# Reordering one step of a software-pipelined transformer loop on TensorE, so that its 64-row products stand in two stretches instead of four

### Which function is being tuned?

```python
# x: (4, 1024, 128); HEADS = 16, DIM_HEAD = 64, WINDOW = 32, DIM_INNER = 341
def attn_layer(x, Wqkv, qs, ksc, Wo):
    q, k, v = heads_of(x @ Wqkv)                    # 3 x 1024 columns
    q, k = l2norm(q) * qs, l2norm(k) * ksc
    q = q * cos * scale + rotate_half(q) * sin * scale
    k = k * cos / scale + rotate_half(k) * sin / scale
    out = local_attention(q, k, v)                  # own window and the one before
    return out @ Wo

def ffn_layer(x, g, bln, W1, b1, W2, b2):
    xn = layer_norm(x) * g + bln
    a, gate = split(xn @ W1 + b1)
    return a * gelu(gate) @ W2 + b2

for i in range(6):
    x = attn_layer(shift_tokens(x), Wqkv[i], q_scale[i], k_scale[i], Wo[i]) + x
    x = ffn_layer(shift_tokens(x), ln_g[i], ln_b[i], W1[i], b1[i], W2[i], b2[i]) + x
```

### What was edited?

The steps of all five engine programs are put in another order, and stages move from one step to another: the score stage of a tile runs in step n + 2 instead of n + 1, attention times values in n + 3, `Wo` in n + 4, the gate and hidden products in n + 5 and the `W2` product in n + 6. TensorE's order in a step (64-row work in capitals):

| | order in a step |
|---|---|
| before | queries, ATTN TRANSPOSES, W2, Q TRANSPOSES, keys, Wo, K TRANSPOSES, gate, PROB TRANSPOSES, MASK, SCORES, ATTENTION, centring, values, hidden, variance |
| after | Wo, PROB TRANSPOSES, Q TRANSPOSES, W2, gate, K TRANSPOSES, ATTENTION, MASK, SCORES, ATTN TRANSPOSES, centring, queries, hidden, variance, keys, values |

Matmuls and their shapes stay. Regions are assigned anew (queries and q transposes and attention in R0, keys and scores in R4, the rest in R2), GpSimd starts a tile's q rotation in step n instead of n + 1, with a second copy of its scaled table, and ScalarE, VectorE and the DMA queue follow in new orders of their own (left out here).

```diff
-        scaled_tables = sb("scaled_tables", [P, 4 * DH])
+        scaled_tables = sb("scaled_tables", [P, 2, 4 * DH])
...
+        def table(slot, i):
...
+                if here(n - 4, l):
+                    pe.wait_ge(wo_in, loaded(n - 4))
+                    free(l, ("activations_made", n - 6))
+                    wait(pe, "attn_in_sbuf", n - 4, l)
+                    for p in range(PAIRS):
+                        mm = pe.matmul(b6[:, 384:512], wo[:, p * DIM:(p + 1) * DIM], attn_out_t[:, p, :],
+                                       start=(p == 0), stop=(p == PAIRS - 1))
+                    mm.then_inc(s["attn_projected"], 1)
...
+                if here(n - 3, l):
+                    free(l, ("values_in_sbuf", n - 1), ("variance_logged", n - 5), ("attn_in_sbuf", n - 4))
+                    wait(pe, "exps_made", n - 3, l)
+                    transposes(R2, probs[:, :, :, :].rearrange("p c a k -> p (c a k)"), "probs_transposed")
+                if here(n - 2, l):
+                    free(l, ("q_normed", n - 1), ("attn_normed", n - 4))
+                    wait(pe, "q_rotated", n - 2, l)
+                    transposes(R0, rotated_q, "q_transposed")
...
+                if here(n - 6, l):
+                    pe.wait_ge(w2_in, loaded(n - 6))
+                    wait(pe, "activations_made", n - 6, l)
                     for c in range(HC):
                         mm = pe.matmul(b7[:, 384:512], w2[:, c * DIM:(c + 1) * DIM], activated[:, c, :],
                                        start=(c == 0), stop=(c == HC - 1))
                     mm.then_inc(s["ffn_projected"], 1)
...
+                if here(n - 5, l):
+                    pe.wait_ge(s["w1_in"], loaded(n - 5))
+                    if not here(n - 6, l):
+                        wait(pe, "mid_normed", n - 5, l)
+                    free(l, ("mid_added", n - 4), ("activations_made", n - 6))
...
+                        mm = pe.matmul(b6[:, c * P:(c + 1) * P], w1_now[:, (HC + c) * P:(HC + c + 1) * P], normed_mid[:, :],
                                        start=True, stop=True)
                     mm.then_inc(s["gate_made"], 1)
...
+                    wait(pe, "k_rotated", n - 2, l)
+                    free(l, ("probs_in_sbuf", n - 3), ("values_in_sbuf", n - 1))
+                    transposes(R2, rotated_k, "k_transposed")
...
+                    free(l, ("q_in_sbuf", n - 2), ("q_normed", n - 1), ("attn_normed", n - 4))
                     pe.sem_inc(s["attn_issued"], 1)
...
+                                mm = pe.matmul(R0[t, o:o + DH], probs_t[q, p, t], values_ring[q, b, p * DH:(p + 1) * DH],
...
                     mm.then_inc(s["attn_made"], 1)
+                if here(n - 2, l):
+                    mask = mask_now[:, :] if par == 0 else maskb[:, 2 * HS:3 * HS]
+                    free(l, ("k_normed", n - 1), ("maxima_subtracted", n - 3))
...
+                    wait(pe, "k_in_sbuf", n - 2, l)
...
+                        pe.matmul(R4[:, a * HS:(a + 1) * HS], spreadb[q, :], mask[q, :], start=True, stop=False, skip_group_check=True)
...
+                    mm.then_inc(s["scores_made"], 1)
                 if here(n - 3, l):
...
+                    wait(pe, "attn_normed", n - 3, l)
+                    transposes(R2, attn_out, "attn_transposed")
+                if here(n - 4, l):
...
+                    wait(pe, "mid_added", n - 4, l)
+                    pe.matmul(b7[:, 0:P], center[:, :], MS[:, :, bass.ds(window(n - 4) * WIN, WIN)],
                               start=True, stop=True).then_inc(s["mid_centred"], 1)
                 if here(n, l):
...
+                    pe.wait_ge(wqkv_in, loaded(n))
+                    wait(pe, "x_copied", n, l)
...
+                    project(n, par, 0, R0, "queries_made")
+                if here(n - 5, l):
+                    wait(pe, "gelu_made", n - 5, l)
...
                     mm.then_inc(s["hidden_made"], 1)
...
+                if here(n - 4, l):
+                    free(l, ("attn_in_sbuf", n - 3), ("variance_logged", n - 5))
+                    wait(pe, "mid_squared", n - 4, l)
+                    pe.matmul(R2[:, 0:P], ones[:, :], centred_squares[:, :], start=True, stop=True).then_inc(s["variance_made"], 1)
+                if here(n, l):
+                    free(l, ("maxima_subtracted", n - 2), ("k_normed", n - 1))
+                    project(n, par, 1, R4, "keys_made")
+                    free(l, ("variance_logged", n - 4), ("attn_in_sbuf", n - 3), ("k_in_sbuf", n - 2), ("values_in_sbuf", n - 1))
+                    project(n, par, 2, R2, "values_made")
...
-                t = n - 1
-                if here(t, l):
-                    w = window(t)
...
+                t, tp = n - 1, 1 - par
                 if here(n, l):
+                    wait(pool, "values_made", n - 2, l)
                     pool.wait_ge(s["x_ready"], n + 1)
-                    wait(pool, "values_made", n - 2, l)
                     pool.tensor_copy(tokens(x_tile[:, par, :]), XS[:, :, bass.ds(window(n) * WIN, WIN)]).then_inc(s["x_copied"], 1)
                 if here(t, l):
-                    wait(pool, "tables_scaled", t, l)
-                    wait(pool, "q_normed", t, l)
-                    wait(pool, "q_transposed", t - 1, l)
-                    pool.tensor_tensor(Q4(rotated_q[:, :]), swapped(normed_q[:, :]), table(1), ALU.mult).then_inc(s["q_sin"], 1)
-                    wait(pool, "q_sin", t, l)
-                    pool.tensor_tensor(Q4(normed_q[:, :]), Q4(normed_q[:, :]), table(0), ALU.mult).then_inc(s["q_cos"], 1)
                     wait(pool, "k_transposed", t - 1, l)
                     wait(pool, "k_normed", t, l)
-                    pool.tensor_tensor(Q4(rotated_k[:, :]), swapped(normed_k[:, :]), table(3), ALU.mult).then_inc(s["k_sin"], 1)
+                    pool.tensor_tensor(Q4(rotated_k[:, :]), swapped(normed_k[:, :]), table(tp, 3), ALU.mult).then_inc(s["k_sin"], 1)
                     wait(pool, "q_cos", t, l)
                     pool.tensor_tensor(rotated_q[:, :], rotated_q[:, :], normed_q[:, :], ALU.add).then_inc(s["q_rotated"], 1)
                     wait(pool, "k_sin", t, l)
-                    pool.tensor_tensor(Q4(normed_k[:, :]), Q4(normed_k[:, :]), table(2), ALU.mult).then_inc(s["k_cos"], 1)
+                    pool.tensor_tensor(Q4(normed_k[:, :]), Q4(normed_k[:, :]), table(tp, 2), ALU.mult).then_inc(s["k_cos"], 1)
+                if here(n, l):
+                    w = window(n)
+                    pool.tensor_tensor(scaled_tables[:, par, :].rearrange("p (c s d) -> p c s d", s=2, d=HALF),
+                                       qf[:, bass.ds(layer(n) * (4 * DH), 4 * DH)].rearrange("p (c s d) -> p c s d", s=2, d=HALF),
+                                       tab[:, bass.ds(w * (4 * HALF), 4 * HALF)].rearrange("p (c d) -> p c d", d=HALF)
+                                       .unsqueeze(2).to_broadcast([P, 4, 2, HALF]), ALU.mult).then_inc(s["tables_scaled"], 1)
+                if here(t, l):
                     wait(pool, "k_cos", t, l)
                     pool.tensor_tensor(rotated_k[:, :], rotated_k[:, :], normed_k[:, :], ALU.add).then_inc(s["k_rotated"], 1)
+                if here(n, l):
+                    wait(pool, "tables_scaled", n, l)
+                    wait(pool, "q_transposed", n - 1, l)
+                    wait(pool, "q_normed", n, l)
+                    pool.tensor_tensor(Q4(rotated_q[:, :]), swapped(normed_q[:, :]), table(par, 1), ALU.mult).then_inc(s["q_sin"], 1)
+                    wait(pool, "q_sin", n, l)
+                    pool.tensor_tensor(Q4(normed_q[:, :]), Q4(normed_q[:, :]), table(par, 0), ALU.mult).then_inc(s["q_cos"], 1)
...
```

More of the change, by code:

```diff
@@ L455, in stream @@
         banks = lambda t: t.rearrange("p (r c k) -> p r c k", r=2, c=PAIRS)
-        def table(i):
-            return scaled_tables[:, i * DH:(i + 1) * DH].rearrange("p (s d) -> p s d", s=2).unsqueeze(1).to_broadcast([P, HEADS, 2, HALF])
+        def table(slot, i):
+            return scaled_tables[:, slot, i * DH:(i + 1) * DH].rearrange("p (s d) -> p s d", s=2).unsqueeze(1).to_broadcast([P, HEADS, 2, HALF])
         def drive(eng, body):
@@ L511, in transposes, with free @@
                 mm.then_inc(s[sig], 1)
-            def body(n, par, l=None):
[L514 to L520, removed]
-                if here(n - 3, l):
-                    wait(pe, "attn_normed", n - 3, l)
-                    if here(n - 1, l):
-                        wait(pe, "values_in_sbuf", n - 1, l)
-                    else:
[L526 to L530, removed]
+            def free(l, *users):
+                for name, t in users:
+                    if here(t, l):
+                        wait(pe, name, t, l)
+                        return
@@ new lines, in body @@
+            def body(n, par, l=None):
+                if here(n - 4, l):
[6 more added lines that the diff above has]
+                    mm.then_inc(s["attn_projected"], 1)
+                if here(n - 3, l):
```

(205 more changed lines are left out.)

44 lines of the change are left out of this document (3 added, 41 removed).

### What did one profiled run look like?

The page is one execution under the profiler, slowest core; times in us unless marked ns, Lnnn a source line. Parts: engine busy times, 40 slices in busy tenths (PEclk is TensorE's granted clock), DMA queues, the critical chain, the costliest instruction groups (busy, mean ns, idle before and its releaser), DMA issues. The chain is left out here.

```text
span 3497.0 us, 176070 instructions
## 1 busy us (share of the span) xinstructions
PE 3236.5 (93%) x74420; PEld 2378.0 (68%) x74420; DVE 2647.3 (76%) x4384; ACT 2637.5 (75%) x4213; POOL 2958.1 (85%) x1733
## 2 busy tenths in 40 slices
PE   4761799999999999999999999999999999999994
PEld 2541467777777777777777777777777777777773
DVE  6565577777777777777777777777777777777776
ACT  4542478888888888888888888888888888888873
POOL 1311789999999999999999999999999999999991
PEclk9565799999999999999999999999999999999996
DMA  0004111111211111211111211111211112111111
GB/s 27 2 10 155 39 32 35 31 36 30 76 30 36 32 34 41 65 36 30 36 30 44 63 35 32 34 34 47 61 30 36 30 36 53 35 33 33 35 32 55
DMA packets 97447, 139.95 MB, mean 40 GB/s; under 512 B 31984, under 2 KB 41584, under 8 KB 96112
## 3 DMA queue, kind: packets, MB, share of 16 engines
q1 hardware_dynamic: 91680, 133.70, 15.2%
q10 hardware_dynamic: 5712, 5.49, 0.5%
HBM read 30.82 MB, written 4.19 MB: 10 GB/s over the span
## 5 line engine op out<-in xcount | busy, mean ns | idle before, releaser
L498 PE MATMUL R<-wqkv,xt 128*128 (+1 forms) x2304 | 1113.0, 606 | 12.8 <-POOL xt L806 6.6
L498 PEld LDWEIGHTS R<-wqkv,xt 128*128 128x128 f32 x2304 | 394.8, 191 | 310.6 <-issue 283.8
L811 POOL TENSOR_TENSOR rotated_q<-normed_q,scaled_tables 128x1024 f32<-128x1024 f32 x192 | 454.1, 2365 | 142.5 <-issue 120.9
L813 POOL TENSOR_TENSOR normed_q<-normed_q,scaled_tables 128x1024 f32<-128x1024 f32 x192 | 455.1, 2370 | 15.1
L822 POOL TENSOR_TENSOR rotated_k<-rotated_k,normed_k 128x1024 f32<-128x1024 f32 x192 | 453.1, 2360 | 15.1
L818 POOL TENSOR_TENSOR rotated_q<-rotated_q,normed_q 128x1024 f32<-128x1024 f32 x192 | 454.6, 2368 | 0.0
L820 POOL TENSOR_TENSOR normed_k<-normed_k,scaled_tables 128x1024 f32<-128x1024 f32 x192 | 454.4, 2367 | 0.0
L816 POOL TENSOR_TENSOR rotated_k<-normed_k,scaled_tables 128x1024 f32<-128x1024 f32 x192 | 452.9, 2359 | 0.0
L551 PEld LDWEIGHTS b<-attn_out_t,wo 128*128 128x128 f32 x3072 | 374.2, 192 | 90.9 <-issue 90.9
L551 PE MATMUL b<-attn_out_t,wo 128*128 128x128 f32 x3072 | 375.2, 275 | 0.3 <-issue 0.3
L698 ACT ACTIVATE attn_out_t<-R 128x1024 f32<-128x1024 f32 x192 | 196.6, 1024 | 211.4 <-PE R L510 211.4
(11 more groups left out here) (278 smaller groups left out, 6872.6 us busy)
## 6 DMA issues: line engine op xcount, KB each, us to landing
values_ring<-values_raw SPq DMA_DIRECT2D x1536, 64.0 KB, 2.0
wqkv<-in_Wqkv SPq DMA_DIRECT2D x6, 1536.0 KB, 6.8
wo<-in_Wo SPq DMA_DIRECT2D x6, 512.0 KB, 4.0
keys_t<-in_zeros SPq DMA_DIRECT2D x5, 512.0 KB, 4.1
w<-in_W ACTq DMA_DIRECT2D x1, 2304.0 KB, 13.5
Y<-in_hidden SPq DMA_DIRECT2D x1, 2048.0 KB, 7.2
memory_res<-in_hidden SPq DMA_DIRECT2D x8, 256.0 KB, 2.9
x_mid<-Y SPq DMA_DIRECT2D x8, 256.0 KB, 2.0
```

The lines of the kernel that those rows point to most:

```text
L498: mm = pe.matmul(region[:, 512 * h:512 * h + 512], x_tile[:, par, :], wf[:, bass.ds(o, 512)], start=True, stop=True)
L811: pool.tensor_tensor(Q4(rotated_q[:, :]), swapped(normed_q[:, :]), table(1), ALU.mult).then_inc(s["q_sin"], 1)
L813: pool.tensor_tensor(Q4(normed_q[:, :]), Q4(normed_q[:, :]), table(0), ALU.mult).then_inc(s["q_cos"], 1)
```

### What were the times without the change?

| What | Value |
|---|---|
| median of the timed runs | 3498.61 us (3497.6 to 3499.65) |
| profiled execution | 3498.83 us, its span 3497.0 us |
| TensorE (PE) busy | 3236.5 us, 93% of the span |
| GpSimd (POOL) busy | 2958.1 us, 85% |
| VectorE (DVE) busy | 2647.3 us, 76% |
| ScalarE (ACT) busy | 2637.5 us, 75% |
| granted TensorE clock | 0.9 or more in nearly every slice of the loop |

### What happened to the run time?

New time over old: 0.9953, so close to no change.

The changed kernel takes 3482.45 us as the median of six runs, and the kernel before 3498.11 us beside it: a ratio of 0.9953, with a 95% interval of 0.9939 to 0.9968. It is faster by 0.5%, where 2.3% was forecast (3419 us). The span of the profiled execution went from 3497.0 to 3478.0 us.

A forecast was written before the change was run, and what follows sets the result against it. The prediction took TensorE to bound the kernel, with GpSimd next in line. From 3499 us it took 90 for shorter steps and added 10 for the deeper pipeline: 3419 us, range 3395 to 3465.

The forecast's parts named there:

- TensorE sets the pace: In the loop: TensorE's groups follow with no idle time, 15.77 us a step, 3028 of 3499 us over 192 tiles.
- going from four stretches of 64-row products to two: TensorE's order in a step: fewer changes between 64-row and 128-row work save up to 0.56 us, counted as 0.5.
- One price for every stretch: TensorE's 64-row work: each separate stretch costs about 0.19 + 0.09 = 0.28 us.
- the matmuls stay the same: TensorE's step: the matmuls are unchanged, so only the cost of changing between 64-row and 128-row work can go.
- the end of a stretch: Transposes on TensorE: 0.64 us when followed by 128-row work, 0.55 us by more 64-row work; priced at 0.09 us.
- The deeper pipeline: End of the kernel: one more stage adds a partly filled step, estimated at 10 us, less than a full 15.3 us.
- the 90 us that the shorter steps were to save: Over 192 steps: the likeliest step is 15.3 us, saving 0.47 us each, 90 us in all.
- The rival on the other side: TensorE and GpSimd coupled more tightly: GpSimd waits 1 us a step, step 16.15 us, kernel 3582 us; slower given 0.10.

### Why was the prediction wrong?

**The direction held, and in the main the mechanism.** The forecast was that TensorE sets the pace, that going from four stretches of 64-row products to two saves about 0.5 us a step, and that the kernel takes 3419 us (3395 to 3465). It took 3482.45 us instead of 3498.11. TensorE does set the pace. The groups of TensorE that the reordering freed of a change between 64-row and 128-row work gave 0.45 us a step. With the work of the changed kernel split into three stretches, the four groups at the new edges took 0.33 us more, and the kernel 3544 us. One price for every stretch (0.28 us in the forecast) does not hold: taking two away gave 0.45 us, adding one cost 0.33 us. What a group loses depends on its own neighbours.

**The step that failed is the sentence that the matmuls stay the same, so that only the cost of changing can move.** The main cause of the small gain is that the scores grew from 1.39 to 1.66 us a step, which took back 0.27 of the 0.45 us. They grew because eight copies of values are issued on the DMA queue from the end of attention on, and the first of them fall on the scores; the new order puts the scores right behind attention, where the old one had long 128-row projections. With the copies held until the scores were made, and nothing else altered, the scores took 1.42 us, the step 15.36 us, and the kernel 3433.97 us, within the range that was forecast. The other way round, three extra copies issued during the mask and scores of the old order made it 3516 us instead of 3495 in the same series.

**It goes with the issues, not with the bytes.** Extra copies with rows of 4 bytes made the scores and attention as slow as copies with rows of 2 KB. And the trace of the kernel before has a stretch in which the core's DMA engines were 98% busy with projection weights, which had been issued almost 4 us earlier, at 2459.61 us (the scores there, then the counts of the same time: PE, PEld, DVE, ACT and POOL busy, clock, DMA share, GB/s):

```profile
2463.42 1.49 PE L591 MATMUL R<-keys_t,queries_t 64*32 64x64 f32 x128
2464.81 0.92 PE L604 MATMUL R<-values_ring,probs_t 64*32 64x64 f32 x71
```

```profile
2463.40:2464.80 1.40, 1.40 (x130) 1.35 (x129) 1.13 (x1) 1.38 (x2) 1.32 (x2) 1.00 0.98 413
```

Those scores took 1.39 us, like any others. The starts of single matmuls in the trace of the changed kernel say when the time is lost. In the median over 184 steps they are those of the run with the copies held, to within 1 ns, until 0.66 us after the scores begin; there the matmuls fall 0.08 us behind, and at about 1.27 us another 0.16 us. Both places lie 0.8 to 0.9 us after the start of an issue (the first two issues start 0.17 us before and 0.38 us after the scores do), and the first lies ahead of the copies' first data, which move at 1.00 us. The Trainium skill says in "SBUF — State Buffer", under "Who interferes with whom", that a DMA never contends with a compute engine for SBUF. For the data the trace agrees (1.39 us at 413 GB/s). The loss beside the issues (1.66 us against 1.42 us) is a measurement of its own, and no run shows it to be a contention for SBUF.

**A smaller miss: changes inside a stretch.** The forecast priced the end of a stretch at 0.09 us, from transposes followed by 128-row work (0.64 us) against transposes followed by 64-row work (0.55 us). In the new order the K transposes are followed by 64-row work, and by that reading should have fallen to 0.55 us; they stayed at 0.64 us. What follows them is attention, whose matmuls have the form 64*32 and not 64*128 as the transposes do. The Trainium skill, "TensorEngine Tiling (Array Packing)", under "Key Properties", says that changing the tiling mode drains TensorE. The trace agrees, in the times and not in a drain that it would show: the prob transposes, followed by work of their own form, take 0.54 us, and those followed by another form, rows or columns, 0.60 to 0.64 us. This is 0.09 us of the step.

**The deeper pipeline cost about what was forecast.** It was put at 10 us. The query product of the first tile starts 0.8 us later; from there to that of tile 20 (the first being 0) it takes 3.7 us longer (333.1 against 329.5 us), and from the query product of the last tile to the end of the span 2.8 us longer. That is 7.3 us. The 171 steps between are 0.154 us shorter each, 26.3 us. The sum, 0.8 + 3.7 + 2.8 - 26.3 = -19.0 us, is the difference of the two spans, 3497.0 and 3478.0 us. So the 90 us that the shorter steps were to save came to 26 us.

**The rival on the other side did not come.** It had GpSimd wait 1 us a step for TensorE and the kernel slower at 3582 us; GpSimd idles about 0.6 us a step in both kernels.

What stays open: why short matmuls stop some 0.9 us after an issue, which part of the handling of a copy does it, and what sets its size. With the three extra issues in the old order (a step of 15.88 us instead of 15.76) the matmuls fall behind at the same distance, 0.9 to 1.0 us, after the second issue, which is in the scores, and after the third, which is in the attention; that is 0.06 us each, where the new order loses 0.08 and 0.16 us. No run looked inside an issue.

### What carries over to other kernels?

When an order is changed on the engine that sets the pace, list what its neighbours will then start, and what it will run beside: here a DMA queue that was released by the end of one group ran into the next one. Queues that are off the critical path have slack to wait (one wait here took the kernel from 0.9953 to 0.9822 of the kernel before), so release them at a point where the pacing engine has long instructions. A group of short matmuls that grows without a wait or a fall of the clock is best looked at in slices of time, by the number of instructions in each, and then by the starts of single instructions.

### What did the runs show of the hardware?

- Issuing DMAs on SyncE's queue slows a dense group of short matmuls on TensorE: 128 matmuls took 1.66 us with the issues and 1.42 us without, at a granted clock of 1.00 in both. Long products were not seen to suffer: with the copies issued from 2011.10 to 2016.04 us, beside the key product, the key and value products took 3.44 us (2014.51 to 2017.95); in the changed kernel, where the issues were over by then (2000.70 to 2005.67 us), they took 3.44 us as well (2006.14 to 2009.58).
- In the changed kernel the time is lost in steps, 0.8 to 0.9 us after an issue starts, the first time before any data of the copies move.
- The rows of the array are not all that makes a change costly: transposes of the form 64*128 ahead of products of the form 64*32 cost as much (0.64 us) as ahead of 128-row work (0.64 us); ahead of work of their own form they take 0.54 us.
